# Order and banks of the first keys in the last stage of a fused eight-image network kernel

## The diff under test

- SP issues `ident` alone first, then the eight first key loads of image 0, then the other 15 constants. `ident` has a semaphore of its own.
- PE starts on `ident` and on two memsets of `vt`, and ACT at once. The waits for all constants and for `small_ready`, on ACT with the square root in front, move to the start of pass -1.
- The keys of the first two images (`early`) use two pairs of banks in turn (0 and 1, 2 and 3), two pairs of `kt` and `vt` in turn, and bank 4 for `kv`. `turn` and `key` of a unit then need the unit before last to be done and not the last.
- The second `kt` and `vt` lie in `hid` and `scaled`, which are joined to one tile and first written by unit 0. Waits for the keys are added to `up`, `down` and `gelu` of the first units.
- The keys of image 0 are at slots 0 to 16 of pass -2, those of image 1 at slots 22 to 38 of pass -1. From image 2 on they are where they were, in the banks where they were.

```diff
-        kt, vt = sb("kt", [128, TPC, 128]), sb("vt", [128, TPC, 132])
+        hid_scaled = sb("hid_scaled", [128, 6 * CH])
+        kt = [sb("kt", [128, TPC, 128]), hid_scaled[:, 0:TPC * 128].rearrange("p (t c) -> p t c", c=128)]
+        vt = [sb("vt", [128, TPC, 132]), hid_scaled[:, CH:CH + TPC * 132].rearrange("p (t c) -> p t c", c=132)]
...
-        hid, scaled = [[sb(f"{n}{k}", [128, CH]) for k in range(3)] for n in ("hid", "scaled")]
+        hid, scaled = [[chunk(hid_scaled, j * 3 + k) for k in range(3)] for j in range(2)]
...
-        kv = lambda s: bank(7)[:, s * 256:s * 256 + 129]
+        early = lambda b: b < 2
+        kv = lambda b, s: bank(4 if early(b) else 7)[:, s * 256:s * 256 + 129]
+        key_bank = lambda b, u, j: bank(u % 2 * 2 + j if early(b) else 5 + j)
+        side = lambda b, u: u % 2 if early(b) else 0
+        keys_from = lambda b: (0, 22)[b] if early(b) else KEYS
...
-                for dst, name in consts:
-                    sp.dma_start(dst, d[name]).then_inc(const_loaded, 16)
...
+                sp.dma_start(ident[:, :], d["ident"]).then_inc(ident_loaded, 16)
                 for b in range(-2, B):
...
                         load_keys(b + 2, range(8))
+                    if b == -2:
+                        for dst, name in consts:
+                            sp.dma_start(dst, d[name]).then_inc(const_loaded, 16)
...
-                pe.wait_ge(const_loaded, 16 * len(consts))
-                pe.wait_ge(small_ready, 1)
+                pe.wait_ge(ident_loaded, 16)
+                pe.wait_ge(ones_done, 2)
...
                 def turn(b, u):
                     n = b * KVS + u
+                    behind = n - 1 if early(b) else n
                     pe.wait_ge(loaded[u % 8], b * 48 + u // 8 * 16 + 16)
-                    if n:
-                        pe.wait_ge(kt_done, n)
-                        pe.wait_ge(vt_done, n)
-                    if u == 0 and b:
+                    if behind > 0:
+                        pe.wait_ge(kt_done, behind)
+                        pe.wait_ge(vt_done, behind)
+                    if u == 0 and not early(b):
                         pe.wait_ge(rows_done, b)
...
                 for b in range(-2, B):
+                    if b == -1:
+                        pe.wait_ge(const_loaded, 16 * len(consts))
+                        pe.wait_ge(small_ready, 1)
...
-                act.wait_ge(bn_in, 1)
-                nc.scalar.activation(bnv[:, 0:1], bn[:, 3:4], ACT.Sqrt, bias=eps_t[:, :]).then_inc(bn_act, 1)
-                act.wait_ge(small_ready, 1)
...
                     act.wait_ge(turn_pe, n + 1)
-                    if n:
-                        act.wait_ge(kv_pe, n)
+                    if behind > 0:
+                        act.wait_ge(kv_pe, behind)
...
                 for b in range(-2, B):
+                    if b == -1:
+                        act.wait_ge(bn_in, 1)
+                        nc.scalar.activation(bnv[:, 0:1], bn[:, 3:4], ACT.Sqrt, bias=eps_t[:, :]).then_inc(bn_act, 1)
+                        act.wait_ge(small_ready, 1)
```

More of the change, by code:

```diff
@@ L1644, in phase_attention @@
         norm = TileNorm(nc, ctx, "d_norm", passed, signals, (3 * B, 4 * B), tables, bank(5), bank(5), [bank(6), bank(7)], 4, True)
[L1645 to L1646 removed]
+        const_loaded, ident_loaded, ones_done, set_done, own, small_ready, bn_in, bn_act = [sem(n) for n in
+            ("const_loaded", "ident_loaded", "ones_done", "set_done", "own", "small_ready", "bn_in", "bn_act")]
         x2_loaded, out_stored = [sem(f"x2_loaded{p}") for p in range(NCH // 2)], sem("out_stored")
@@ L1868, in turn @@
                     n = b * KVS + u
+                    behind = n - 1 if early(b) else n
                     pe.wait_ge(loaded[u % 8], b * 48 + u // 8 * 16 + 16)
-                    if n:
-                        pe.wait_ge(kt_done, n)
-                        pe.wait_ge(vt_done, n)
-                    if u == 0 and b:
+                    if behind > 0:
+                        pe.wait_ge(kt_done, behind)
+                        pe.wait_ge(vt_done, behind)
+                    if u == 0 and not early(b):
                         pe.wait_ge(rows_done, b)
                     for t in range(TPC):
-                        nc.tensor.transpose(bank(5)[:, t * 128:(t + 1) * 128], buf[u % 8][:, t * 128:(t + 1) * 128], ident[:, :])
-                        last = nc.tensor.transpose(bank(6)[:, t * 128:(t + 1) * 128], buf[u % 8][:, CH + t * 128:CH + (t + 1) * 128], ident[:, :])
+                        nc.tensor.transpose(key_bank(b, u, 0)[:, t * 128:(t + 1) * 128], buf[u % 8][:, t * 128:(t + 1) * 128], ident[:, :])
+                        last = nc.tensor.transpose(key_bank(b, u, 1)[:, t * 128:(t + 1) * 128], buf[u % 8][:, CH + t * 128:CH + (t + 1) * 128], ident[:, :])
                     last.then_inc(turn_pe, 1)
                 def products(b, u):
-                    n = b * KVS + u
+                    n, k = b * KVS + u, side(b, u)
                     pe.wait_ge(kt_done, n + 1)
                     pe.wait_ge(vt_done, n + 1)
-                    if u == 0 and b:
+                    if u == 0 and b == 1:
+                        pe.wait_ge(kv_ready, 1)
+                    if u == 0 and not early(b):
                         pe.wait_ge(exp_in, b)
                     for t in range(TPC):
-                        last = nc.tensor.matmul(kv(u // NCH), kt[:, t, :], vt[:, t, 0:129],
+                        last = nc.tensor.matmul(kv(b, u // NCH), kt[k][:, t, :], vt[k][:, t, 0:129],
                                                 start=(u % NCH == 0 and t == 0), stop=(u % NCH == NCH - 1 and t == TPC - 1))
@@ L1925, in keys @@
                 def keys(b, i):
[L1926 to L1929, removed]
+                    u = i - keys_from(b)
+                    if 0 <= u < KVS:
+                        turn(b, u)
+                    if 0 < u <= KVS:
+                        products(b, u - 1)
                 for b in range(-2, B):
+                    if b == -1:
+                        pe.wait_ge(const_loaded, 16 * len(consts))
+                        pe.wait_ge(small_ready, 1)
                     for i in range(UNITS):
@@ L1981, in key @@
                 def key(b, u):
-                    n = b * KVS + u
+                    n, k = b * KVS + u, side(b, u)
+                    behind = n - 1 if early(b) else n
                     act.wait_ge(turn_pe, n + 1)
-                    if n:
-                        act.wait_ge(kv_pe, n)
-                    nc.scalar.activation(kt[:, :, :].rearrange("p t c -> p (t c)"), bank(5), ACT.Relu).then_inc(kt_done, 1)
-                    nc.scalar.activation(vt[:, :, 0:128], bank(6).rearrange("p (t c) -> p t c", c=128), ACT.Copy).then_inc(vt_done, 1)
+                    if behind > 0:
+                        act.wait_ge(kv_pe, behind)
+                    nc.scalar.activation(kt[k][:, :, :], key_bank(b, u, 0).rearrange("p (t c) -> p t c", c=128), ACT.Relu).then_inc(kt_done, 1)
+                    nc.scalar.activation(vt[k][:, :, 0:128], key_bank(b, u, 1).rearrange("p (t c) -> p t c", c=128), ACT.Copy).then_inc(vt_done, 1)
                 def attend(b, i):
@@ L2016, in _ @@
                         if b + 2 < B:
-                            if KEYS <= i < KEYS + KVS:
-                                key(b + 2, i - KEYS)
+                            if 0 <= i - keys_from(b + 2) < KVS:
+                                key(b + 2, i - keys_from(b + 2))
                             if i >= RELU:
@@ L2051, in _ @@
             def _(dve):
+                for k in range(2):
+                    nc.vector.memset(vt[k][:, :, :], 1.0).then_inc(ones_done, 1)
                 setup = Chain(dve, set_done)
```

15 lines of the change are left out of this document (11 added, 4 removed).

## What the kernel has to compute

```python
# qkv: 1x1 convolution of the normed x; agg: 5x5 depthwise and grouped 1x1 of qkv
k, v = relu(k), v                       # 32 heads of 8 channels, from qkv and from agg
kv  = einsum("bgnd,bgne->bgde", k, concat([v, 1]))    # sum over the 4096 pixels
out = einsum("bgnd,bgde->bgne", relu(q), kv)
x   = x + batchnorm(w_proj @ (out[..., :8] / (out[..., 8:] + eps)))
t   = layernorm(tokens(x));  p = softmax(t @ router.T);  keep the 2 largest of 8, normed to sum 1
out = t + t_residual + sum_e combine[:, e] * (gelu(t @ w1[e] + b1[e]) @ w2[e] + b2[e])
```

## The kernel as it stood

| what | us |
|---|---|
| median of 3 executions | 3741.39 |
| lowest, highest | 3738.98, 3753.02 |
| the profiled execution, its own time | 3733.62 |
| the profiled execution, span of its trace | 3731.8 |

### Profiler output for the unedited kernel

One profiled execution on the slowest core, in us unless ns is written; L12 is line 12 of the kernel. 1 busy time (PEld: TensorE's weight loads), 2 busy tenths in 40 slices (PEclk: granted clock), 3 DMA queues, 4 the chain that ended last, 5 costly groups with the idle time before them and its releaser, 6 DMA issues. The chain is left out here.

```text
span 3731.8 us, 66873 instructions
## 1 busy us (share of the span) xinstructions
PE 3180.7 (85%) x27136; PEld 1709.0 (46%) x27136; DVE 1662.4 (45%) x2331; ACT 1523.1 (41%) x2263; POOL 811.6 (22%) x694
## 2 busy tenths in 40 slices
PE   5656575598989995999995669999999999999999
PEld 1146322344444552565664244646454554546444
DVE  5723265465555533111111344545464554545453
ACT  3311243266666663112122244535354444445433
POOL 2410242133333443111110102121211112121221
PEclk8768665799999996999998799999999999999999
DMA  5321464323333324777776231313223131313000
GB/s 187 147 74 23 160 237 181 139 83 131 127 128 130 140 110 159 193 216 207 215 197 187 78 119 51 109 67 102 80 76 106 46 102 57 119 46 124 12 12 23
DMA packets 192537, 438.59 MB, mean 118 GB/s; under 512 B 33340, under 2 KB 100156, under 8 KB 183740
## 3 DMA queue, kind: packets, MB, share of 16 engines
q1 hardware_dynamic: 192356, 436.20, 35.0%
HBM read 247.40 MB, written 188.75 MB: 117 GB/s over the span
## 5 line engine op out<-in xcount | busy, mean ns | idle before, releaser
L2088 DVE TENSOR_TENSOR d_scaled<-d_hid,d_ps 128x512 f32<-128x512 f32 x512 | 331.4, 684 | 604.6 <-PE d_ps L1788 553.3
L1777 PE MATMUL d_ps<-d_scaled,d_w 128*128 128x512 f32 x1024 | 527.8, 597 | 1.3 <-DVE d_scaled L2088 1.3
L1956 ACT ACTIVATE d_hid<-d_ps,d_b 128x512 f32<-128x512 f32 x512 | 350.3, 687 | 381.2 <-PE d_ps L1768 374.5
L1519 PE MATMUL c_ps<-c_pad,c_weight 32*32 32x512 f32 x13824 | 473.8, 600 | 25.7 <-ACT c_pad L1471 18.8
L1519 PEld LDWEIGHTS c_ps<-c_pad,c_weight 32*32 32x32 f32 x13824 | 286.6, 103 | 212.4 <-issue 128.8
L1766 PE MATMUL d_ps<-d_tnh,d_w1h 128*128 128x512 f32 x512 | 295.4, 577 | 9.2 <-ACT d_hid L1956 9.2
L1135 PE MATMUL b_ps<-b_hid,b_w2s 128*128 128x512 f32 x512 | 272.6, 618 | 13.0 <-ACT b_hid L1204 7.2
L1204 ACT ACTIVATE b_hid<-b_ps,b_w1s 128x512 f32<-128x512 f32 x256 | 174.1, 687 | 205.4 <-PE b_ps L1128 203.6
L2038 POOL CAST d_tnh<-d_TN 128x512 fp32r<-128x512 f32 x64 | 40.4, 631 | 989.2 <-PE d_ps L1768 966.6
L1777 PEld LDWEIGHTS d_ps<-d_scaled,d_w 128*128 128x128 f32 x1024 | 195.6, 191 | 44.8 <-DVE d_scaled L2088 2.7
L1580 DVE COPY c_pad<-c_P 128x1024 f32<-128x1024 f32 x48 | 33.4, 696 | 404.6 <-PE c_ps L1519 377.4
(11 more groups left out here) (265 smaller groups left out, 5787.0 us busy)
## 6 DMA issues: line engine op xcount, KB each, us to landing
scratch_qkv<-b_qkv SPq DMA_DIRECT2D x64, 768.0 KB, 3.5
c_P<-scratch_qkv SPq DMA_DIRECT2D x192, 256.0 KB, 4.7
scratch_agg<-c_out SPq DMA_DIRECT2D x192, 256.0 KB, 4.9
d_buf<-scratch_qkv SPq DMA_DIRECT2D x96, 512.0 KB, 4.1
d_buf<-scratch_agg SPq DMA_DIRECT2D x96, 512.0 KB, 3.6
p_X<-in_x SPq DMA_DIRECT2D x8, 2048.0 KB, 7.7
scratch_s<-p_X SPq DMA_DIRECT2D x8, 2048.0 KB, 6.3
m_X<-scratch_s SPq DMA_DIRECT2D x8, 2048.0 KB, 7.6
```

Source lines behind the costliest of these rows:

```text
L1519: end = nc.tensor.matmul(ps[on(i), k * QUADS + h, :].rearrange("p (b r w) -> p b r w", b=2, w=HB), weight[k][on(q), 2 * r + x, on(h)], pad ...
L1777: nc.tensor.matmul(moe_bank, w2[:, e, :], scaled[n % 3][:, :], start=False, stop=(e == E - 1)).then_inc(moe_pe, 1)
L1956: nc.scalar.activation(hid[n % 3][:, :], hid_bank(n), ACT.Gelu, bias=b1[:, n % E:n % E + 1]).then_inc(hid_done, 1)
L2088: nc.vector.tensor_tensor(scaled[n % 3][:, :], hid[n % 3][:, :], spread_bank(n), ALU.mult).then_inc(scaled_done, 1)
```

## A guess before measuring

Only the stage's start, 231.6 us up to pass 0, could give anything, TensorE being busy from there. 3733.6 - 31.5 - 15.5 + 4 = 3690.6; with the median 7.8 above the profiled execution, 3698 us, range 3685 to 3716.

## Measured

Faster: a run takes 1.3% less time than it did.

The changed kernel took 3689.72 us (median of 4, 3683.35 to 3696.70) against 3740.24 us (median of 4) for the kernel before: the ratio is 0.9868, 95% interval 0.9848 to 0.9889, so it is 1.3% faster. Forecast were 3698 us and a range of 3685 to 3716. The profiled execution has a span of 3688.4 us, 43.4 less than before.

What follows compares the result with a forecast made beforehand.

Steps and rivals of the forecast that it cites:

- Part A: The start and the keys of image 0: first denominators at 2028.1 against 2059.58, a gain of 31.5 us.
- wait for unit 8: Keys of image 0: PE finishes units 0 to 7 by about 2001, waits for key 8 until about 2004.
- The tail of 10.4: Image 0, last transpose to first denominators: 10.4 us and not 5.5, with the square root behind six ReLUs.
- Part B: The keys of image 1 moved into the norm: `turn_parts` at 2197.4 in place of 2212.68, taken as 15.5 us.
- 39.5: Image 1's keys in the norm: their last products end 39.5 us after image 0's last `project`.
- 11.4: Norm and router: 11.4 us from `cast_inverse` to the routing's first reduction, all of which stays.
- 20.8: The routing of image 0, no longer covered by keys: 20.8 us in which PE has nothing.
- Part C: The start of pass 0: half clock after PE's rest of about 20 us costs 4 us, bounds 1 and 8.
- 1: Rival: the transfers bound the first keys, the gain there is 15.6 and the time 3714 us; chance 0.08.
- 2: Rival: image 1's keys do not overlap with the norm, reduction at 63.4 and not 50.9, 3711 us; chance 0.12.
- 3: Rival: the clock stays at half through the keys of both images, 14 us slower, 3755 us; chance 0.04.
- 4: Rival: more than forecast, no half clock in pass 0 and no stalls in the norm, 3689 us; chance 0.06.

Runs made afterwards that it cites:

- sqrt_early: The changed kernel with ACT's square root in slot 9 of pass -2, ahead of the ReLUs: 3679.59 us (one execution).
- banks_only: The changed kernel with constants, waits and square root back at the start, image 1's keys in slots 47 to 63: median 3692.69 us.
- keys47: The changed kernel with the keys of image 1 back in slots 47 to 63, still in two pairs: median 3688.00 us.
- filler: The changed kernel with 160 idle transposes of the identity on PE during the routing of image 0: 3691.22 us (one execution).

## Afterwards

### Why the prediction was right, and where it was not

The forecast was 43 us and the medians differ by 50.5. Two things have to be kept apart. In the profiled execution the sum said 3690.6, and it took 3690.16. To this the forecast added the 7.8 us by which the median of before lay above its profiled execution, and that distance did not carry over: the changed kernel's median is 0.4 under its own. By the marks, the stage is 48.1 us shorter from its first transfer to the end.

**Part A (31.5): right in size, 30.8 in this profile and 28.7 on average over the five with this code.** The unit of 1.8 us was measured at 1.77. The wait for unit 8 was there, 3.4 us long. The first transpose came 2 us later than said, since the first of eight loads issued together took 5.3 us to land and not 3.6. The tail of 10.4 (its six terms add up to 10.3) was 10.1, by the mechanism named, and sqrt_early shows that mechanism: 4.9 us of it are the square root's place. The forecast priced the wait for unit 8 alone and not the half clock that came with it in seven of eight profiles; that is why 28.7 and not 30.8 is the better number for this part. What it did not say either is how little the early start then brings. Against banks_only the first transpose is 13.6 us earlier and the first denominators 5.5, and only 3.5 on average over the five profiles (49.8 against 53.3): the wait, the clock and the longer tail (10.1 against 5.0) take the rest.

**Part B (15.5): the size was off, 18.6, just outside its own 10 to 18.** From the last `project` to `turn_parts` 68.4 us, against a forecast of 71.7. The term "39.5" for the last products was 38.2, "11.4" for casts and logits 10.7, and "20.8" for the routing 19.5, where the table load had been taken as part of the chain and was not. And the step was read too narrowly. I priced the move and the banks together; keys47 shows that the banks give 20.4 there in the old slots and that the move takes 1.8 back. The cover that I called bare is the reason. Among the norm's steps the keys lengthen that stretch by 13.5 us (48.9 against 35.4); behind the router they add 11.7 to a routing of 19.5 (31.2). The routing hides more of them than the norm does.

**Part C (4, bounds 1 and 8): wrong, 0.3.** The step that failed is the cost of the half clock at the start of pass 0. The half clock was there, but for about 3 of the first 4 us, and filler, without it, gained nothing that can be told: at the full clock PE is done sooner and waits for DVE instead. The prediction had said that some of this time waits for DVE anyway; it was nearly all of it.

A term is missing. From the first denominators to the last `project` the forecast took no change; it was 67.1 us and not 66.1 (64.5 to 68.6 over the kernels here), with the granted clock moving about in that stretch. So 31.5 + 15.5 - 4 = 43.0 became 30.8 - 1.0 + 18.6 - 0.3 = 48.1, and the 4.6 us by which the stage began late bring the span's difference to 43.4 (up to rounding). That it meets the forecast's 43.0 is chance.

**The rivals.** 1 fell: 391 GB/s were moved while the keys ran. 2 fell: the keys overlap with the norm, 48.9 us and not 63.4. 3 fell: but for the first 3 us, and the falls behind the wait for unit 8 in other profiles, the clock was 1.00 in both key stretches; filler has it at 1.00 for 19 us on transposes alone. 4 came nearest by its number, 3689, but not by its condition: the half clock was there and cost next to nothing. Nor does its sum come out; without the 4 of part C and the 1.4 of stalls the forecast gives 3692.6.

### What to carry to other kernels

When a chain of short steps goes round through one buffer, count what the ring costs before moving it: here the second pair of banks and buffers was worth 45.7 us with the keys where they stood, and all moves without it 10.9. Work that is moved away from a place may have been hiding something there; price what is bared, and try the second pair in the old place too: banks_only and keys47 have all but a few us of the gain with fewer moves. After moving work to the front, follow each in-order list to the next mark. A 0.3 us square root behind six ReLUs cost 4.9 us, an exponential behind two units' copies 5.8 (3.5 came back when it moved ahead), and constants in the middle of a load list a wait of 2.4 to 4.8, mostly with half clock behind it.

### What the runs showed of the hardware

Transposes alone kept the granted clock at 1.00: filler's 160, busy for 17.6 of 19 us, with eight matmuls of the logits and their turning at the start of that window. They also brought it up from half. In the changed kernel PE's first work is at 1991.52, its first product at 1994.73, and all between are transposes:

```profile
1991.50:1994.40 2.90, 2.88 (x14) 2.90 (x15) 0.00 (x0) 0.91 (x2) 0.00 (x0) 0.50 1.04 355
1994.60:1997.60 3.00, 3.00 (x29) 2.96 (x28) 0.00 (x0) 1.92 (x4) 0.00 (x0) 1.00 1.00 364
```

The Trainium skill, "TensorE: Matmul & The Clock Gate", Part 4 (PE-mode transpose), says that the full clock does not engage for transposes, and the prediction weighed this. It did not hold for these float32 transposes.

Of the group of eight 512 KB loads issued together at 1986.10, the first landed after 5.3 us (4.7 to 5.5 in the ten profiles where these loads stand behind `ident` alone) and the eighth after 11.0. The median over the later loads of before was 3.6 us.
